# A sigmoid by tanh, a clip in one instruction, a joint bias for four heads, and a new order of turns

### What does this kernel compute?

```python
# first attention
G = clip(sigmoid(X_heads @ gw_w.T), 1e-6)
Gc = exp(clip(cumsum(log(G)), -30.0, 30.0)) + 1e-6
...
K2 = X[:, :-1] @ k2_w.T
K2 = sigmoid(K2 / sqrt(dim) * 0.02)
W2 = cumsum(K2 (x) E)
...
# both layers of local attention, 8 heads, 128 queries on up to 256 keys
q = l2norm(q) * qs ; k = l2norm(k) * ksc ; q, k = rotary_xpos(q, k)
sim = einsum(q * 8.0, k), masked to the window
attn = softmax(sim)
out = attn @ v
```

### What does the change do?

ScalarE applies tanh instead of the exponential to the k2 product, and VectorE then adds 1 and multiplies by 0.5 in one instruction; before, it added 1 and took a reciprocal in a second instruction. The two clips of the summed logarithms become one instruction with two operations. The bias of the exponentials is made once for four heads, after the maxima of the second pair, and ScalarE waits for it before the first exponential of the four. The strings of turns and the starting points of all five engines are new; every engine keeps the number of its turns.

```diff
@@ DVE_STEPS
-DVE_STEPS = [..., "bd1", "K2T_1", "K2T",
+DVE_STEPS = [..., "bd1", "K2T",
-             "Lmin", "Lclip", "Gc", ...
+             "Lclip", "Gc", ...
-             ... "m0", "nb0", "m1", "nb1", "m2", "nb2", "m3", "nb3", ...
+             ... "m0", "m1", "nb1", "m2", "m3", "nb3", ...
@@ PERIOD, BEGIN: all strings are new, for instance
-    "sp": "BBDDDCDAAAACCCBBBBDDDDADAAACACCBCBDBBCACA",
+    "sp": "ACDDDADAACCCCABBBBDDDAADAADCCCABBCCBBBABD",
...
 BEGIN = {
-    "sp": {"A": (3, 1), "B": (0, 1), "C": (2, 1), "D": (2, 1)},
-    "pool": {"A": (3, 1), "B": (23, 0), "C": (24, 0), "D": (4, 1)},
-    "act": {"A": (1, 1), "B": (35, 0), "C": (38, 0), "D": (7, 1)},
-    "pe": {"A": (1, 1), "B": (47, 0), "C": (0, 1), "D": (5, 1)},
-    "dve": {"A": (2, 1), "B": (58, 0), "C": (60, 0), "D": (8, 1)},
+    "sp": {"A": (2, 1), "B": (2, 1), "C": (1, 1), "D": (2, 1)},
+    "pool": {"A": (2, 1), "B": (24, 0), "C": (1, 1), "D": (2, 1)},
+    "act": {"A": (1, 1), "B": (38, 0), "C": (0, 1), "D": (3, 1)},
+    "pe": {"A": (1, 1), "B": (51, 0), "C": (0, 1), "D": (1, 1)},
+    "dve": {"A": (2, 1), "B": (59, 0), "C": (1, 1), "D": (2, 1)},
 }
@@ ScalarE, stage kT
-                    A(K2T[u], S[:, D:2 * D].rearrange("p (t n) -> p t n", t=LT), ACT.Exp,
-                      scale=-0.02 / D ** 0.5).then_inc(*I(u, "K2T"))
+                    A(K2T[u], S[:, D:2 * D].rearrange("p (t n) -> p t n", t=LT), ACT.Tanh,
+                      scale=0.01 / D ** 0.5).then_inc(*I(u, "K2T"))
@@ ScalarE, stages sA and sB
-                        act.wait_ge(dve_done[u], at(dve_done, u, f"nb{i}_{l}"))
+                        act.wait_ge(dve_done[u], at(dve_done, u, f"nb{PAIRS[s][1]}_{l}"))
@@ VectorE, stage kT
-            def sigmoid_of_exp(u, t, step):
-                v.tensor_scalar(t, t, 1.0, None, ALU.add).then_inc(*I(u, step + "_1"))
-                dve.wait_ge(dve_done[u], at(dve_done, u, step + "_1"))
-                v.reciprocal(t, t).then_inc(*I(u, step))
...
-                    sigmoid_of_exp(u, K2Tf[u], "K2T")
+                    v.tensor_scalar(K2Tf[u], K2Tf[u], 1.0, 0.5, ALU.add, ALU.mult).then_inc(*I(u, "K2T"))
@@ VectorE, stage cum
-                    v.tensor_scalar(lc[u][:, :], S[:, 0:LH], 30.0, None, ALU.min).then_inc(*I(u, "Lmin"))
-                    dve.wait_ge(dve_done[u], at(dve_done, u, "Lmin"))
-                    v.tensor_scalar(lc[u][:, :], lc[u][:, :], -30.0, None, ALU.max).then_inc(*I(u, "Lclip"))
+                    v.tensor_scalar(lc[u][:, :], S[:, 0:LH], 30.0, -30.0, ALU.min, ALU.max).then_inc(*I(u, "Lclip"))
@@ VectorE, stages sA and sB, n is 0 for the first pair and 1 for the second
-                        v.scalar_tensor_tensor(nb[u][:, 2 * i:2 * i + 2], mx[u][:, 2 * i:2 * i + 2], -1.0,
-                                               sc8[u][:, 2 * i:2 * i + 2], ALU.mult,
-                                               ALU.mult).then_inc(*I(u, f"nb{i}_{l}"))
+                        if n:
+                            both = slice(2 * i - 2, 2 * i + 2)
+                            v.scalar_tensor_tensor(nb[u][:, both], mx[u][:, both], -1.0, sc8[u][:, both], ALU.mult,
+                                                   ALU.mult).then_inc(*I(u, f"nb{i}_{l}"))
```

More of the change, by code:

```diff
@@ L55 @@
              *layered(["hT", "v", "sq", "qT", "kT", "e0", "e1", "e2", "e3", "p0", "p2", "rdT", "h2T", "gelu", "gelu2"])]
-DVE_STEPS = ["ln0_stats", "ln0_agg", "ln0_eps", "X", "Qm", "bd1", "K2T_1", "K2T",
+DVE_STEPS = ["ln0_stats", "ln0_agg", "ln0_eps", "X", "Qm", "bd1", "K2T",
              "rdot", "rsum", "gsum", "e1", "sig", "G", "R", "A1a", "A1b",
-             "Lmin", "Lclip", "Gc", "rGc", "u", "O1", "dS1", "En",
+             "Lclip", "Gc", "rGc", "u", "O1", "dS1", "En",
              "A2a", "A2b", "O", "dS2", "lnc_stats", "lnc_agg", "lnc_eps", "lnc", "mid_x",
              "lnz_stats", "lnz_agg", "lnz_eps", "z",
-             *layered(["ss", "ss_clip", "t1", "t2", "rot", "kn", "sc8", "m0", "nb0", "m1", "nb1", "m2", "nb2",
+             *layered(["ss", "ss_clip", "t1", "t2", "rot", "kn", "sc8", "m0", "m1", "nb1", "m2",
                        "m3", "nb3", "p1", "p3", "rden", "oT", "x", "st_a", "st_b", "ln_agg", "ln_eps", "hn",
@@ L78 @@
 PERIOD = {
-    "sp": "BBDDDCDAAAACCCBBBBDDDDADAAACACCBCBDBBCACA",
[L80 to L89, removed]
+    "sp": "ACDDDADAACCCCABBBBDDDAADAADCCCABBCCBBBABD",
+    "pool": "CDCDDBAABBBDCDDACABCAAACCDCDDDDAABCCAAAACCDDABBBCCBBBDBBBADBCADDCCADAACDBAABBDCBCDBABCADBCCA"
+          "DDBDACAACB",
+    "act": "DDAACDAACBCDCCADBBCBDACABDCBACACBDBDDACAABCCDBADDBDDCADDAAAACDACBCCBBCDADCBDCADABDCBADCBBBAB"
+          "CDAABDDCDDDCCBDABCBDACABAAABACCCBADCDBDCBBCBBBBAABCCACBDBCDAADDB",
+    "pe": "DDCBDABDACACDBCADBCDDACABDDCBDAACCAADACCDCADCBACDACDDABACABCCDBBDABBDABDCBDCABDDBACAADDBADBC"
+          "BCADACCDADDCBDCBADCDAAADBCDACABCBACBADBCADBBDCBCDDCCDBDABBADBCBDACBDBACABAABACDACCDDBCDBADBC"
+          "DBBCBBACABBAACBCCACCABCBBDBA",
+    "dve": "CDDBDDDAABDBDBBBAAABCDCCDADCCACCADDACBDACBCDABABBACCDACBDDCADCDDAADCCACAABACCDCDDBDBDAAABACC"
+          "CABBDDCBDDCBAABCDABBACBDDABBBDCCDAADDCBACBBCABBDAADBCDBCCCBBAADDADDDBCBBDDCABDACDBAABBDADDCC"
+          "CCCBAABDACCBADCACDADABBBBBCDCCABBADBBABACDBDBCCBCBACABDDCBDAAAACCADCCACB",
 }
 BEGIN = {
[5 rows of a table removed]
[5 rows of a table added]
 }
```

### Where does the old version spend its time?

How to read it: one execution, slowest core, us unless ns; L and a number is a source line. 1 busy time by engine, 2 the same in 40 slices (tenths; PEclk the granted TensorE clock), 3 DMA queues, 4 the chain that set the end, 5 groups by cost and what they waited for, 6 DMA issues and landing times.

```text
span 1935.3 us, 40692 instructions
## 1 busy us (share of the span) xinstructions
PE 1849.8 (96%) x14976; PEld 1405.8 (73%) x14976; DVE 1569.2 (81%) x4819; ACT 1068.5 (55%) x2572; POOL 715.2 (37%) x1073
## 2 busy tenths in 40 slices
PE   6999999999999999999999999999999999999998
PEld 4568865878758787587875878658786687866877
DVE  7977899668996789967899678996789867899675
ACT  3356655565465654656545565455654556546563
POOL 3633255322552225422254222542226422264221
PEclk8999999999999999999999999999999999999999
DMA  7010100101000010010100101001010010100101
GB/s 232 2 38 24 56 20 2 38 25 57 18 12 31 21 57 18 12 38 17 55 18 13 37 28 50 12 14 37 28 54 7 14 36 28 54 7 14 36 27 36
DMA packets 60341, 64.02 MB, mean 33 GB/s; under 512 B 17116, under 2 KB 42224, under 8 KB 60144
## 3 DMA queue, kind: packets, MB, share of 16 engines
q1 hardware_dynamic: 55536, 57.24, 8.9%
q10 hardware_dynamic: 4608, 4.20, 0.6%
HBM read 19.43 MB, written 4.19 MB: 12 GB/s over the span
## 4 chain that ended last, share of the span: by engine, by line
PE 60%; DVE 25%; issue 9%; POOL 4%; ACT 2%; DMA 0%; SPq 0%; POOLq 0%; DVEq 0%; ACTq 0%
PE psum L938 11%; PE psum L849 7%; PE psum L950 6%; PE psum L907 5%; PE psum L916 5%; PE psum L890 5%; PE psum L839 4%; DVE big L993 4%; PE psum L872 4%; PE psum L696 3%; DVE V L1005 2%; PE psum L856 2%; PE psum L823 1%; PE psum L897 1%; POOL zz L526 1%
## 5 line engine op out<-in xcount | busy, mean ns | idle before, releaser
L409 POOL TENSOR_TENSOR rstd<-ve,mhalf 128x1 f32<-128x1 f32 x192 | 106.3, 554 | 739.6 <-DVE ve L1207 482.6
L938 PE MATMUL psum<-hT,w 128*128 128x128 f32 x2560 | 325.3, 277 | 3.7 <-DVE big L1224 2.8
L938 PEld LDWEIGHTS psum<-hT,w 128*128 128x128 f32 x2560 | 304.4, 191 | 23.2 <-issue 15.6
L557 ACT ACTIVATE big<-big,gr 128x256 f32<-128x256 f32 (+1 forms) x512 | 294.3, 579 | 25.0 <-DVE gr L1171 23.8
L526 POOL TENSOR_TENSOR zz<-zz,mhalf 128x16 f32<-128x16 f32 x64 | 186.4, 2913 | 144.9 <-DVE zz L1125 144.9
L849 PE MATMUL psum<-wqkv,hT 128*128 128x512 f32 x512 | 231.5, 595 | 0.0
L557 ACT ACT_TABLE_LOAD x172 | 220.7, 1283 | 3.8 <-PEq L1254 0.8
L557 ACT ACTIVATE big<-psum 128x512 f32<-128x512 f32 (+2 forms) x192 | 135.7, 720 | 139.6 <-PE psum L849 134.3
L1165 DVE CUSTOM_DVE_ANT_0 big<-psum,band 128x256 f32<-128x256 f32 (+1 forms) x512 | 186.9, 402 | 28.2 <-issue 26.7
L557 ACT ACTIVATE hT<-psum 128x256 f32<-128x256 f32 x128 | 49.0, 383 | 240.3 <-PE psum L830 131.7
L950 PE MATMUL psum<-w,big 128*128 128x256 f32 x768 | 178.2, 382 | 3.5 <-DVE big L1224 3.1
(11 more groups left out here) (143 smaller groups left out, 3702.2 us busy)
## 6 DMA issues: line engine op xcount, KB each, us to landing
K<-K SPq DMA_DIRECT2D x64, 256.0 KB, 2.4
V<-V SPq DMA_DIRECT2D x64, 256.0 KB, 2.5
K<-x SPq DMA_DIRECT2D x32, 128.0 KB, 2.3
x<-x SPq DMA_DIRECT2D x32, 128.0 KB, 2.3
out<-V ACTq DMA_DIRECT2D x32, 128.0 KB, 1.8
w<-w SPq DMA_DIRECT2D x6, 640.0 KB
hT<-X SPq DMA_DIRECT2D x64, 56.0 KB, 1.9
wqkv<-wqkv SPq DMA_DIRECT2D x2, 1536.0 KB
```

Of the source, the lines that this page charges most:

```text
L409: g.tensor_tensor(rstd[u][:, :], ve[u][:, :], mhalf[:, 0:1], ALU.pow).then_inc(*I(u, name))
L557: return nc.scalar.activation(out_, in_, func, **kw)
L938: ins = mm(S[:, c + n * P:c + (n + 1) * P], w1_s[l][:, k, o + j * P:o + (j + 1) * P], hT[u][:, k, 1:P + 1], start=k == 0, stop=k == KD - 1)
```

### How long did it take before?

| | before |
|---|---|
| median of 3 runs | 1938.15 us (1937.24 to 1939.44) |
| profiled execution, its own time | 1937.04 us |
| its span in the profile | 1935.3 us |
| mean granted TensorE clock | 0.997 |
| TensorE busy | 1849.8 us (96%), 14976 instructions |
| VectorE busy | 1569.2 us (81%), 4819 instructions |
| ScalarE busy | 1068.5 us (55%), 2572 instructions |
| GpSimd busy | 715.2 us (37%), 1073 instructions |
| chain that ended last, by engine | TensorE 60%, VectorE 25%, issue 9%, GpSimd 4%, ScalarE 2% |

### What did the forecast say?

The prediction took TensorE to bound most of each period of about 240 us and VectorE one part. Its only counted term was 20 us from the reciprocals: 1938 - 20 = 1918 us, range 1899 to 1938 us.

### Faster or slower?

The edit saved 0.57% of the run time.

| | before | after |
|---|---|---|
| median | 1938.07 us of 5 runs (1937.24 to 1939.44) | 1926.09 us of 5 runs (1925.81 to 1930.62) |
| profiled execution, its own time | 1937.04 us | 1925.81 us |
| its span in the profile | 1935.3 us | 1924.1 us |
| VectorE busy | 1569.2 us | 1483.5 us |
| TensorE busy | 1849.8 us | 1849.8 us |

The ratio is 0.9943, with a 95% interval of 0.9931 to 0.9955: the change takes 12.0 us off. VectorE's busy time fell by 85.7 us; the experiments show that not all of it is work taken off by the new operations. TensorE did the same work in the same busy time, and only its idle time shrank, by the 11.2 us that the span shrank.

A forecast was written before the change was run, and what follows sets the result against it.

The forecast's parts named there:

- The bound: TensorE bounds most of each period, VectorE the first attention; about 56 us of TensorE's idle time winnable over eight periods.
- The work taken off VectorE: Reciprocals 56.1 us, half of the bias products 24 us, half of the clip about 6 us: together 86 us of VectorE.
- The reciprocals: Sigmoid's reciprocals on VectorE: 39 us, 2% of the chain that ended last; half should return as time, 20 us.
- Tanh costs what the exponential cost: On ScalarE, tanh has the exponential's shape and should cost the same.
- slower case: Tanh's own table adds up to 32 ScalarE loads, 41 us; exponentials wait for two pairs of maxima; about 1950 us.
- The bias products count as nothing: The 24 us of bias products saved on VectorE lie where TensorE is full, so they were counted as no gain.
- The new order is no term of its own: The engines' new order of turns was given no time of its own, only width of the range.

### Why the forecast time held though two of its steps did not

The main cause of the 12.0 us is the sigmoid by tanh, which takes 32 reciprocals of 1.75 us off VectorE: put alone into the kernel before, it took 1922.6 against 1938.5 us, 15.9 us less. The other parts cancel in large part. The joint bias alone cost 11.2 us (1949.7 us), and the new order of turns gained 7.5 us with the new operations (1933.6 to 1926.1 us). -15.9 + 11.2 - 7.5 = -12.2 us, against -12.0 measured, so that the joined clip, which was not run alone, is worth nothing that shows. The prices of tanh and of the joint bias hold in the old order of turns. In the new order the sigmoid by tanh and the joined clip together are worth 71 us (1998.6 us with the old operations, 1927.3 us when only the bias for each pair of heads is kept), and the joint bias costs nothing.

- **The bound.** The prediction held TensorE to be the bound for most of a period and VectorE in the first attention, with 7 us of idle TensorE to win in each of the eight periods. That was right as a ceiling and far from what came: the sigmoid by tanh alone won 1.25 us in each of the six whole periods in the middle of the run (1438.1 to 1430.6 us) and 5.5 us at the start. After the whole change TensorE still idles for 7.2 us in the part of a period that was called bound by VectorE.
- **The work taken off VectorE.** The prediction added up 86 us, and VectorE's busy time did fall by 85.7 us. That agreement is luck. With all new operations in the old order of turns it fell by 65.7 us (1569.2 to 1503.5 us); the other 20.0 us came with the new order, which with the old operations took 12.8 us off (to 1556.4 us). Durations of single instructions, which the prediction summed, are not the union of busy time: with the old operations in the new order, the instruction behind the reciprocal of 1.75 us that started at 746.58 us started at 748.25 us, before the reciprocal had ended.
- **The reciprocals.** They were forecast at 20 us, half of their 39 us on the chain that ended last. Alone they gave 15.9 us. The mechanism was right and the size near: 41% instead of half of the chain's share came back. TensorE's wait for VectorE at one transpose of the first attention fell from 19.7 to 5.7 us. The half was a guess, and part of the 15.9 us is not a shorter wait: 2.2 us are TensorE's busy time in the first 220 us, where the granted clock from 40 to 48 us rose from 0.79 to 1.00.
- **Tanh costs what the exponential cost.** This held: with tanh alone there were 172 table loads of 1283 ns, as before, so that none of the 32 more of the slower case came. In the trace with tanh alone, an exponential at 484.64 us (`gc`, 0.22 us) follows a tanh at 483.34 us (`V`, 0.38 us) with no load between the two. ScalarE's 64 instructions of 128x256 from PSUM to `V`, 32 of which are the exponentials or the tanh, took 381 ns at the mean in both kernels. The fall to 144 after the change comes with the new order, as the new order with the old operations also has 144.
- **The bias products count as nothing.** This step failed. It priced the joint bias by VectorE's busy time (24 us, where TensorE is full) and not by the moment at which its reader may start. The first exponential of four heads now waits for the maxima of the second pair. With that wait alone put into the kernel before and the products kept, the kernel took 1953.3 against 1938.1 us, 15.2 us more; ScalarE's waiting for a bias rose from 23.8 to 111.5 us, and 11.5 us of waiting for the exponentials appeared on TensorE. (Its whole idle time grew by 8.6 us and its busy time by 6.5 us, the latter for a reason that no run isolates.) The saved products gave only about 4 us of that back. The prediction named this wait, but only in its slower case, without a price of its own.
- **The new order is no term of its own.** This step failed too. It is worth 7.5 us with the new operations, and it lies at the ends: the six whole periods in the middle take 1439.3 us in the old order and 1439.9 us in the new one, the stretches ahead of them and behind them together 492.0 and 484.2 us. It also changes what the other parts are worth. In the new order the joint bias is free: undoing it there gave 1927.3 against 1926.1 us, within the spread. And the same order with the old operations took 1998.6 us, 60 us more than before: two reciprocals of 1.75 us hold up an input of TensorE in each period, it idles for 3.1 to 3.5 us, and its granted clock falls for about 10 us (it is 0.52 from 758 to 768 us).

So why do the six periods of the kernel before and after look alike, 1438.1 and 1439.9 us? Not because VectorE's work didn't matter there. Tanh took 7.5 us off them, and the joint bias alone put 10.3 us on (1448.4 us). The two traces together show only the sum. The measured time, 1926.1 us, was 8 us above the forecast 1918 us and inside the range. That it came so near is partly luck: an unforecast loss of 11 us and an unforecast gain of 7.5 us stood against each other. The gain forecast was 20 us and the one measured 12.0 us.

Left open is why the new order has the cheaper ends. The clock is a small part of it: with the new operations in both, 6.2 of the 7.8 us between the ends are idle time of TensorE and 1.6 us its busy time. A look at the kernels before and after alone would make it seem larger. These rows give busy time by stretch (columns: stretch, length, busy us of TensorE, its weight loads, VectorE, ScalarE and GpSimd, granted clock, DMA share and GB/s) from 19 to 26 us after the start. Before, at a granted clock of 0.51:

```profile
19.00:26.00 7.00, 5.96 (x21) 4.06 (x22) 3.84 (x10) 2.69 (x5) 2.28 (x9) 0.51 0.77 171
```

With the new operations in the old order, at 0.76:

```profile
19.00:26.00 7.00, 5.99 (x32) 4.39 (x32) 4.08 (x10) 3.33 (x7) 1.44 (x6) 0.76 0.70 163
```

After, at 1.00, with more than double the matmuls of before in the same time:

```profile
19.00:26.00 7.00, 6.68 (x47) 4.75 (x45) 6.82 (x20) 5.57 (x12) 1.40 (x2) 1.00 0.67 145
```

No run joined tanh and a bias for each pair in an order of turns made for them; tanh alone in the old order, at 1922.6 us, is faster than the whole change.

### What carries over to other kernels?

Price a merged instruction by the moment at which its first reader may start, not by the busy time that it saves: here 23 us of saved instructions (47.6 to 24.8 us in the old order) came with a wait that cost 15 us. In a kernel whose order of instructions is fixed by hand, the order and the operations belong together, so test an edit in the old order and in the new one before you credit either; two traces whose steady parts are equally long can hide a gain of 7 us and a loss of 10 us.

### What did the runs show of the hardware?

A reciprocal of 128x256 on VectorE took 1753 ns, against 283 ns at the median for an addition and a product in one instruction on the same tile. It is large enough to hold up what stands behind it on the engine: with the old operations in the new order of turns, two of them delayed an input of TensorE by 3.40 us, TensorE stood idle for 3.45 us (3.1 to 3.5 us in each of the six whole periods), and at the end of that gap the granted clock fell to 0.52 for about 10 us. Four matmuls of 64x512 took 2.08 us there instead of 1.13, while the kernel after, whose longest wait of TensorE in its six whole periods was 1.3 us, had a granted clock of 1.00 over them. The mean granted clock of the whole run was 0.979 with the old operations and 1.0 in the kernel after.
